# Narrow attention with a three-deep PSUM ring: score pairs together, maxima pairs together

## The diff under test

In each slot the order on TensorE was score pair 0, maxima pair 0, first half of the weighted sums of the step before, score pair 1, maxima pair 1, second half. It becomes both score pairs, first half, both maxima pairs, second half. The ring's order follows. No instruction is added or removed, and the orders on ScalarE and VectorE stay.

```diff
@@
-        ring += [("s", 2 * n) for n in first] + [("m", 2 * m) for m in m_now]
-        ring += [("s", 2 * n + 1) for n in first] + [("m", 2 * m + 1) for m in m_now]
+        ring += [("s", 2 * n + p) for n in first for p in range(2)] + [("m", 2 * m + p) for m in m_now for p in range(2)]
         ring += [("s", 2 * n + p) for n in rest for p in range(2)]
@@
                     for n in s_now[0:1]:
                         score(n, 0)
+                        score(n, 1)
+                    for n in behind[0:1]:
+                        apply(n, 0)
                     for n in m_now:
                         maxima(n, 0)
-                    for n in behind[0:1]:
-                        apply(n, 0)
-                    for n in s_now[0:1]:
-                        score(n, 1)
-                    for n in m_now:
                         maxima(n, 1)
                     for n in behind[0:1]:
                         apply(n, 1)
```

## What the kernel has to compute

```python
# attention a
scores = jnp.einsum('bqhd,bkhd->bhqk', q, k) * d ** (-0.5)
scores = jnp.where(_mask(s)[None, None], -jnp.inf, scores)     # upper triangle
attn = jax.nn.softmax(scores, axis=-1)
ctx = jnp.einsum('bhqk,bkhd->bqhd', attn, v).reshape(b, s, e)
return ctx @ out_proj_w.T + out_proj_b
...
# attention b
scores = jnp.einsum('bhid,bhjd->bhij', Q, K) / scale
QJ = jnp.einsum('bhid,hde->bhie', jnp.tanh(Q), J_attn)
delta = jnp.einsum('bhie,bhje->bhij', QJ, jnp.tanh(K))
scores = scores + lambda_attn * delta
scores = jnp.where(causal, -jnp.inf, scores)
probs = jax.nn.softmax(scores, axis=-1)
out = jnp.einsum('bhij,bhjd->bhid', probs, V)
```

## Where the time went without the edit

| what | value |
|---|---|
| time, median of 3 (lowest to highest) | 3709.53 us (3697.51 to 3710.31) |
| profiled execution: time, span | 3704.84 us, 3703.1 us |
| granted TensorE clock, mean over the span | 0.834 |
| busy: PE, DVE, ACT, POOL | 90%, 64%, 56%, 40% |
| maxima reductions of both attentions, first and last start | 52.2 us, 1331.8 us |
| 300 to 400 us (attention a): PE, DVE, ACT busy us; clock | 94.87, 63.27, 64.20; 0.87 |
| 500 to 600 us (end of attention a and after) | 89.58, 65.04, 65.15; 0.93 |
| 1000 to 1100 us (attention b) | 97.56, 60.35, 61.35; 0.98 |

### One profiled run, no edit

The page is one execution under the profiler, slowest core; times in us unless marked ns, Lnnn a source line. Parts: engine busy times, 40 slices in busy tenths (PEclk is TensorE's granted clock), DMA queues, the critical chain, the costliest instruction groups (busy, mean ns, idle before and its releaser), DMA issues. The chain is left out here.

```text
span 3703.1 us, 47288 instructions
## 1 busy us (share of the span) xinstructions
PE 3326.8 (90%) x18478; PEld 1154.1 (31%) x18478; DVE 2373.8 (64%) x2977; ACT 2089.5 (56%) x2743; POOL 1481.6 (40%) x1018
## 2 busy tenths in 40 slices
PE   6889989888999998788888786999999999999987
PEld 3223323432333234111111153333333333333324
DVE  3766672246566623799999845766666666666624
ACT  2456565234654653799999742545455555555544
POOL 3534510022212000000000002888888888888880
PEclk7779988778998988555555576999999999999998
DMA  2000000000000000221212001000000010000000
GB/s 94 24 24 24 13 1 1 0 1 1 1 1 1 1 1 34 20 19 13 19 13 19 1 1 29 15 15 15 15 15 15 17 27 15 15 15 15 15 1 12
DMA packets 52511, 53.64 MB, mean 14 GB/s; under 512 B 41473, under 2 KB 42625, under 8 KB 51778
## 3 DMA queue, kind: packets, MB, share of 16 engines
q1 hardware_dynamic: 49698, 41.18, 6.2%
q0 software_dynamic: 2592, 9.44, 0.8%
HBM read 25.44 MB, written 4.19 MB: 8 GB/s over the span
## 5 line engine op out<-in xcount | busy, mean ns | idle before, releaser
L1621 POOL TENSOR_TENSOR wi_acc<-wi_acc,wi_pr 128x1024 f32<-128x1024 f32 x448 | 1054.3, 2353 | 148.4 <-ACT wi_pr L1815 99.8
L829 DVE TENSOR_REDUCE na_pmax<-ps 128x2 f32<-128x1024 f32 (+3 forms) x640 | 671.6, 1063 | 443.5 <-PE ps L658 222.1
L1815 ACT ACTIVATE wi_pr<-ps,d_undo 128x1024 f32<-128x1024 f32 x512 | 562.3, 1113 | 591.1 <-PE ps L1651 554.3
L1870 DVE TENSOR_REDUCE wi_pmax<-ps 128x1 f32<-128x512 f32 x1024 | 658.8, 686 | 353.1 <-PE ps L1693 352.3
L787 ACT ACTIVATE na_pr<-ps,n_undo 128x1024 f32<-128x1024 f32 (+3 forms) x640 | 617.1, 986 | 394.0 <-PE ps L639 231.2
L1194 PE MATMUL ps<-di_qs,di_ks 72*128 72x512 bf16 x1024 | 528.6, 620 | 85.8 <-ACT ps L1222 28.2
L1205 DVE TENSOR_REDUCE di_m_head<-ps 128x1 f32<-128x1024 f32 x512 | 580.6, 1211 | 15.2 <-PE ps L1194 15.2
L1222 ACT ACTIVATE ps<-ps,di_m_head 128x1024 f32<-128x1024 f32 x512 | 557.1, 1091 | 21.6 <-DVE di_m_head L1205 21.5
L1665 PE MATMUL ps<-wi_pr,wi_v 128*64 128x512 f32 x2048 | 494.4, 603 | 1.2 <-ACT wi_pr L1815 1.2
L683 PE MATMUL ps<-na_pr,na_vs 128*32 128x256 f32 (+1 forms) x4608 | 379.2, 416 | 10.9 <-ACT na_us L779 10.2
L1648 PE MATMUL ps<-wi_qq,wi_kk 128*128 128x512 f16 x1024 | 309.9, 384 | 6.8 <-ACT wi_pr L1815 5.9
(11 more groups left out here) (324 smaller groups left out, 3531.5 us busy)
## 6 DMA issues: line engine op xcount, KB each, us to landing
wi_qq<-wi_high SPq DMA_DIRECT2D x32, 256.0 KB, 4.3
bf_tu<-f_up POOLq DMA_DIRECT2D x9, 512.0 KB, 4.6
bf_td<-f_down POOLq DMA_DIRECT2D x9, 512.0 KB, 5.1
di_qs<-dq_parts SPq DMA_DIRECT2D x144, 32.0 KB
di_ks<-dk_parts SPq DMA_DIRECT2D x144, 32.0 KB
wi_kh<-wi_high SPq DMA_DIRECT2D x16, 256.0 KB, 3.1
wi_kk<-wi_high SPq DMA_DIRECT2D x16, 256.0 KB, 4.8
wi_kk<-wi_low SPq DMA_DIRECT2D x16, 256.0 KB, 4.7
```

What stands on the lines that cost most here:

```text
L829: nc.vector.tensor_reduce(pmax[:, u % 2, 2 * p:2 * p + 2, tile - CH * c, kc], pair(("m", 2 * n + x))[:, :, 0:m], AX.X, ALU.max).then_inc(m ...
L1621: nc.gpsimd.tensor_tensor(part, so_far, pr[:, n % RING, :], ALU.add).then_inc(summed.sem, 2 if t == 1 else 1)
L1815: nc.scalar.activation(pr[:, n % RING, :], ps[:, slot(n):slot(n) + 2, :].rearrange("p a b -> p (a b)"), ACT.Exp, scale=w["d_undo"][:, inde ...
L1870: nc.vector.tensor_reduce(pmax[:, 2 * j + n:2 * j + n + 1], bank(e + n), AX.X, ALU.max).then_inc(took_v.sem, 1)
```

## Timing with the edit

Change in run time: +1.4%.

The kernel with the change took 3760.89 us, median of 4 runs (3755.70 to 3767.15), against 3709.92 us for the kernel before on the same chip: a ratio of 1.0145, 95% interval 1.0116 to 1.0173. It is slower by 51 us.

What follows compares the result with a forecast made beforehand. It took TensorE, held by a ring of three pairs of PSUM banks, to bound both narrow attentions. Full steps lose 31 us in a and 10 in b, less 14: net +27 us, 3737 us, 8 in 10 between 3688 and 3775.

Steps and rivals of the forecast that it cites:

- The loop: Maxima pairs, both attentions: one pair (0.39 us), two reductions (2 x 1.225 us), about 0.1 us handing over: 2.94 us against 2.49.
- The second loop: First score waits for the second exponential: 0.39 + 2.12 + 0.1 = 2.6 us in attention a, near 3.0 in b.
- What full steps lose: Some 70 steps full on both sides per attention: 0.45 us each in a (31 us), some 0.15 us in b (10 us).
- its loss at 10 us: Attention b, slowed by TensorE already: some 70 full steps lose some 0.15 us each, 10 us.
- The term for a full step: Attention b: a step full on both sides loses some 0.15 us.
- The credit of 14 us for side products: VectorE's small jobs lengthen the loop (some us), TensorE's side products at step end fall into its waits: together 14 us off.
- its +27 us: Whole kernel: net loss after 31 us in a, 10 us in b and 14 us taken off, giving 3737 us.

## Afterwards

### Why the prediction was right in its direction and too small in its sum

**The main cause.** The changed order is 51 us slower (3761 against 3710 us, ratio 1.0145, 1.0116 to 1.0173) for two reasons of about the same size. The first maxima pair of each step now waits in the three-deep PSUM ring for both reductions of the step before. And TensorE ran at 1.2 GHz more often. To part the two, take the kernel by slots (a slot is one turn of its plan: up to one maxima step, one or two score steps and one side product) and call a slot fast when its mean granted clock is above 0.75. Of 56.7 us that the slots of the profiled executions grew by, 26.6 us are in slots fast in both kernels, and 29.0 us net in slots that changed their level.

The first part is shown to come from the reductions. With every maxima reduction cut from 1.22 to 0.43 us in both orders, slots fast in both changed by -1.1 us, and the changed order as a whole was 26.5 us faster than the old one (3658.4 against 3684.9 us). With the exponentials cut short instead and the reductions whole, they grew by 52.2 us, and the whole was 93 us slower (3700.3 against 3607.3 us). So neither the order by itself nor the loop of the exponentials makes this part. The second part is measured; what moved the clock is not shown.

**The loop was named and sized rightly.** The prediction said that the loop is one pair, two reductions and a handing over, 2.94 us, where the old order took 2.49 us a step. The trace has 2.84 us between maxima pairs (213.81 to 216.65 us). Two reductions in a row took 2.36 us there and not 2 x 1.225 us. With short exponentials the loop has 2.85 us against 2.26 us in the old order, where VectorE did eight reductions in 8.61 us without a pause. TensorE's wait for reductions ahead of maxima pairs rose from 40.7 to 90.9 us in the weight loads.

**The second loop, of a score pair and two exponentials, was right in attention a, and minor.** It was put at 2.6 us in attention a; exponentials come 2.61 us apart. In attention b it was put near 3.0 us; there they come 2.82 us apart in undisturbed full steps, 2.71 us before.

**What full steps lose was put too high.** The sum charged some 70 full steps of attention a with 0.45 us each, and as many of b with 0.15 us. The kernel's plan has 46 slots in a and 47 in b that are full on both sides. They come in short runs between masked and double ones, and in most of them the scores went only from 2.49 to 2.60 us in a, and from 2.71 to 2.82 us in b: the longer maxima loop first eats TensorE's slack behind the scores. Full slots with one score step and no side product, fast in both kernels, grew by 4.7 us together (39 slots), where the prediction had 41 us for full steps.

**Double slots had no term.** Slots with a maxima step, two score steps and no side product, fast in both, grew by 10.8 us (17 slots), the most of any kind. With short reductions they grew by 0.7 us.

**The failed step was the clock, which the sum left out.** The sum priced every step at the full clock. Yet 43 slots were fast before and slow after, and grew by 56.6 us; 23 went the other way and gave 27.6 us back. The same work of attention a took 72 us at a granted clock of 0.93 before and 97 us at 0.63 after; that of attention b 103 us at 0.95 and 129 us at 0.70. In the first, TensorE was nearly without idle at either level (96% and 92% busy), so a lower clock lengthens it: half a weighted sum takes 1.08 us instead of 0.64.

What brought the clock down stays open. In three pairs the order whose weight loads waited longer for reductions had the lower clock in attention b: 0.83 against 0.88 as the kernels are, 0.84 against 0.88 with short reductions (there it was the old order, 147 against 20 us of waits), 0.82 against 0.89 with short exponentials. Across the pairs it does not hold: the old order waited 147 us with short reductions and 138 us with short exponentials, at 0.84 and 0.89. Nor does it hold in a fourth pair, where VectorE took the side products late in both orders: the changed order waited 116 us and the old one 91 us, yet attention b had a clock of 0.82 in the changed order and 0.80 in the old one. In that pair slots fast in both still grew by 21.5 us, but slots that changed their level gave 5.1 us back, and the medians were 7 us apart (3811.7 us for the changed order, 3818.9 us for the old one). The page "TensorE: Matmul & The Clock Gate" of the Trainium skill, in its section "A second HAM failure mode: psum-queue depth-cycling", tells of something like it in another kernel: cycling through PSUM banks leaves TensorE idle for short times between groups of matmuls, often enough that its clock swings between its two levels. The trace has both, idles of 0.17 us at first maxima pairs and a granted clock of 0.70 where it had been 0.95; that the one brings the other is not shown, as no run held the clock fixed while the waits stayed.

**Attention b was mis-sized for this reason.** The prediction put its loss at 10 us, as TensorE is slower there already; it lost 28 us, as much as a. The term for a full step was near (0.15 us against 0.11 us); 26 us came in the one stretch where the clock fell from 0.95 to 0.70.

**The credit of 14 us for side products is not to be seen.** The prediction let TensorE's side products fall into its new waits. Slots with a maxima step, one score step and a product that VectorE takes grew by 31 us in all (40 slots), most of it by the clock: those fast in both grew by 4.6 us (19 slots). Those with a product that ScalarE takes grew by 4.0 us where fast in both (32 slots). Slots with scores and without a maxima step gained 25 us (30 slots), but again mostly by the clock: those fast in both gained 4.3 us (18 slots).

The predicted 3737 us was below the measured 3761 us, inside its range of 3688 to 3775. That its +27 us is near the 26.6 us of the slots fast in both is luck: a term too large (full steps) met a credit that did not come and slots that had no term, and the clock is missing.

### What to carry to other kernels

In a ring of buffers with two consumers, alternate their entries, so that each entry waits on a buffer whose consumer had time since. Two entries of the same consumer in a row, in a ring that is no deeper than one step, put both its pieces of work and the producer's into one loop, and in the full steps shown that consumer idled 0.49 us in every turn. It matters when the consumer's work is long: with reductions of 0.43 us the changed order cost nothing in slots at the higher clock. Before a change to a stage that TensorE bounds, look at the granted clock there: if it stands near 1.0 for long, price a stretch of the stage at the lower level as well. And when two kernels are compared, part the slots that kept their clock from those that changed it before a mechanism is read from the total.

### What the runs showed of the hardware that was not expected

The granted clock stayed at its lower level while TensorE was busy for nine tenths of the time. This is the windows view of 26 us of attention a after the change: TensorE busy 23.38 of 26 us, granted clock 0.50.

```profile
382.00:408.00 26.00, 23.38 (x155) 9.13 (x154) 11.94 (x16) 8.11 (x12) 9.88 (x10) 0.50 0.00 1
```

The same slots took 15 us in the kernel before, at a granted clock of 1.00 with TensorE busy for 14.92 of them:

```profile
372.30:387.30 15.00, 14.92 (x158) 6.91 (x162) 11.25 (x14) 8.27 (x13) 8.42 (x10) 1.00 0.01 1
```

What ends such a stretch was not tried.
